# Two early tiles ahead of the second weight slab, and down weights kept resident through the last pass

## The diff under test

In the first unit the int32 load of slab 1 is issued after the loads of tiles 4 and 5; the first two tiles are normed together; tiles 4 and 5 get statistics and norm in hidden piece 0 and their transposes after piece 1; tiles 6 and 7 follow in pieces 2 and 3.

In the last pass (the property `last` holds for all four of its units) one buffer `wdr` holds all down weights, loaded once during the gu part of its first unit. The down products there have 512 output columns rather than 256, in blocks of 128 tokens, except the very last block, which stays in two halves. Between these units the transposes are by DMA rather than by TensorE.

```diff
+        return self.kind == "F" and self.s == 1 and self.ffn == 1
...
         by_pe = pv is None or pv.from_int or (pv.kind == "Q" and pv.g == 0) or (
-            pv.kind == "F" and not pv.shared and pv.G == 512)
+            pv.kind == "F" and not pv.shared and pv.G == 512 and not pv.last)
...
+    wdr = at("wdr", 110592, 24 * 1024, BF16)
...
-                if u.from_int and i == 3 and k == 15:
-                    for l in range(4, 8):
-                        transposes(e, u.t0 + l)
+                if u.from_int and i == 1 and k == 15:
+                    transposes(e, u.t0 + 4)
+                    transposes(e, u.t0 + 5)
+                if u.from_int and i == 3 and k == 10:
+                    transposes(e, u.t0 + 6)
+                if u.from_int and i == 3 and k == 13:
+                    transposes(e, u.t0 + 7)
...
+                    if u.last and i < 2:
+                        e.wait_ge(d_wr[i], 16 * 12)
...
+                if u.last and R < N_R - 1:
...
+                    inst = e.matmul(down_bank(u, R),
+                                    h[:, k * G + (i // 2) * 128: k * G + (i // 2 + 1) * 128],
+                                    wdr[:, o:o + 512], start=(k == 0), stop=(k == 23))
...
-            if u.from_int and what == "gu" and k == 13 and i == 3:
-                for l in range(4, 8):
-                    evacuate(e, u.t0 + l)
+            if u.from_int and what == "gu" and k == 13 and i in (1, 3):
+                evacuate(e, u.t0 + 3 + i)
+                evacuate(e, u.t0 + 4 + i)
...
-                if k == 2 and 1 <= i <= 4:
+                if k == 2 and i == 1:
+                    ln_norm(e, u.t0)
+                    ln_norm(e, u.t0 + 1)
+                if k == 2 and 3 <= i <= 4:
                     ln_norm(e, u.t0 + i - 1)
...
-                if u.from_int and k == 3 and 1 <= i <= 3:
-                    ln_stats(e, u.t0 + 3 + i + i // 3)
-                if u.from_int and i == 2 and k == 5:
-                    ln_norm(e, u.t0 + 4)
-                    ln_stats(e, u.t0 + 6)
-                    ln_norm(e, u.t0 + 5)
-                if u.from_int and i == 3 and k == 5:
-                    ln_norm(e, u.t0 + 6)
-                    ln_norm(e, u.t0 + 7)
+                if u.from_int and k == 3 and i in (0, 2):
+
+                    for l in (4 + i, 5 + i):
+                        ln_stats(e, u.t0 + l)
+                    for l in (4 + i, 5 + i):
+                        ln_norm(e, u.t0 + l)
...
-                    load_int_gu(1)
                 if k == 3 and 1 <= i <= 4:
                     x_load(e, u.t0 + i + 3)
+                if k == 4 and i == 2:
+                    load_int_gu(1)
...
+                if u.last and u.g == 0 and k == 10:
+                    if i == 0:
+
+                        e.wait_ge(s_pv, 1024)
+                        e.wait_ge(s_st, 1024)
+
+                    Q, h0 = i // 6, 4 * (i % 6)
+                    e.dma_start(wdr[:].rearrange("p (h o) -> p h o", h=24)
+                                [:, h0:h0 + 4, Q * 256:(Q + 1) * 256],
+                                wdT.ap()[Q].rearrange("p (h o) -> p h o", h=24)
+                                [:, h0:h0 + 4, :]).then_inc(d_wr[Q // 2], 16)
```

More of the change, by code:

```diff
@@ L67, with last @@
     R0: int = 0
+    @property
+    def last(self):
+        return self.kind == "F" and self.s == 1 and self.ffn == 1
     @property
@@ L312, in build_program @@
     d_wd = sems("d_wd", 2)
+    d_wr = sems("d_wr", 2)
     s_g = sem("s_g")
@@ L597, in ffn_pe @@
                 if k == 0:
-                    if tp == 0:
+                    if u.last and i < 2:
+                        e.wait_ge(d_wr[i], 16 * 12)
+                    if tp == 0 and not u.last:
                         if u.from_int:
@@ L613, in ffn_pe @@
                     transposes(e, nx.t0 + i - 1)
+                if u.last and R < N_R - 1:
+                    if i == 0 and k == 23:
+                        e.wait_ge(s_h, u.j0 + u.nu)
+                    o = k * 1024 + (i % 2) * 512
+                    inst = e.matmul(down_bank(u, R),
+                                    h[:, k * G + (i // 2) * 128: k * G + (i // 2 + 1) * 128],
+                                    wdr[:, o:o + 512], start=(k == 0), stop=(k == 23))
+                    if k == 23:
+                        inst.then_inc(s_dn, 1)
+                    yield
+                    continue
                 a = k // 12
                 out = down_half(u, R, a)
+                if u.last:
+                    for hc in (2 * (k % 12), 2 * (k % 12) + 1):
+                        o = hc * 1024 + 512 + a * 256
+                        inst = e.matmul(out, h[:, hc * G + 384: hc * G + 512], wdr[:, o:o + 256],
+                                        start=(hc == 0), stop=(hc == 23))
+                    if k == 11:
+                        inst.then_inc(s_dnl, 1)
+                    if k == 23:
+                        inst.then_inc(s_dn, 1)
+                    yield
+                    continue
                 for hc in (2 * (k % 12), 2 * (k % 12) + 1):
@@ L623, in ffn_pe @@
                                     start=(hc == 0), stop=(hc == 23))
-                if nx is None and i == u.nd - 1 and k == 11:
-                    inst.then_inc(s_dnl, 1)
                 if k == 23:
@@ L819, in load_quarter @@
             Q = u.Q0 + c
-            if (u.from_int and c < 4) or (c == 4 and (nx is None or nx.kind == "Q")):
+            if (u.from_int and c < 4) or u.last or (
+                    c == 4 and (nx is None or nx.kind == "Q" or nx.last)):
                 return
@@ L838, in load_residual @@
                 await_x2(e, u.s, u.row)
+            if u.last:
+                r0, c0 = u.row + d // 2 * 128, d % 2 * 512
+                e.dma_start(rb[:, sl * 512:(sl + 1) * 512], src[r0:r0 + 128, c0:c0 + 512]
+                            ).then_inc(d_r[sl], 16)
+                return
             e.dma_start(rb[:, sl * 512:(sl + 1) * 512].rearrange("p (a t) -> p a t", a=2),
@@ L937, in ffn_sp @@
                     R = N_R - 1
-                    r0, c0 = u.row + (u.tp - 1) * 256, 768
+                    r0, c0 = u.row + 384, 512
                     for a in range(2):
@@ L941, in ffn_sp @@
                         e.wait_ge(s_dol, a + 1)
-                        e.dma_start(target(u)[r0 + a * 128: r0 + (a + 1) * 128, c0:c0 + 256],
+                        e.dma_start(target(u)[r0:r0 + 128, c0 + a * 256: c0 + (a + 1) * 256],
                                     rb[:, o:o + 256]).then_inc(d_rol, 16)
@@ L955, in store @@
             e.wait_ge(s_do, R + 1)
+            if u.last:
+                r0, c0 = u.row + d // 2 * 128, d % 2 * 512
+                e.dma_start(dst[r0:r0 + 128, c0:c0 + 512], rb[:, sl * 512:(sl + 1) * 512]
+                            ).then_inc(d_ro[sl], 16)
+                return
             e.dma_start(dst[r0:r0 + 256, oq * 256:(oq + 1) * 256].rearrange(
```

## The program it belongs to

```python
x = x + 0.5 * ffn(layernorm(x), w_gate, w_up, w_down)
x = x + attention(layernorm(x) * ln_g + ln_b, Wq, bq, Wk, bk, Wv, bv)   # 16 heads of 64
x = x + 0.5 * ffn(layernorm(x), w_gate, w_up, w_down)

def ffn(x, w_gate, w_up, w_down):          # int32 weights, hidden 3072, times 1/127
    h = silu(x @ wg.T) * (x @ wu.T)
    return h @ wd.T
```

## Where the time went without the edit

| | before |
|---|---|
| time, median of 3 runs | 2996.92 us |
| profiled execution, its own time | 2997.47 us |
| span of the profile (slowest core) | 2995.9 us |
| TensorE (PE) busy | 2937.8 us, 98% |
| VectorE (DVE) busy | 1078.4 us, 36% |
| ScalarE (ACT) busy | 1403.0 us, 47% |
| chain that ended last | PE 91%, DVE 3%, issue 2%, DMA 2%, ACT 2% |
| mean granted TensorE clock, each core | 0.999 |
| bytes moved by DMA | 541.19 MB |

### One profiled run, no edit

One profiled execution on the slowest core, in us unless ns is written; L12 is line 12 of the kernel. 1 busy time (PEld: TensorE's weight loads), 2 busy tenths in 40 slices (PEclk: granted clock), 3 DMA queues, 4 the chain that ended last, 5 costly groups with the idle time before them and its releaser, 6 DMA issues.

```text
span 2995.9 us, 65786 instructions; the slowest of 8 cores (2989.0 to 2995.9 us)
## 1 busy us (share of the span) xinstructions
PE 2937.8 (98%) x24592; PEld 1647.6 (55%) x24874; DVE 1078.4 (36%) x1923; ACT 1403.0 (47%) x1549; POOL 316.7 (11%) x559
## 2 busy tenths in 40 slices
PE   7999999999999999999999999999999999999999
PEld 3458448544464464554654446446455465747556
DVE  4443122554433424424355443342442431313321
ACT  2110110223777777777722377777777772010110
POOL 2112001100011010110110001101011010101000
PEclk9999999999999999999999999999999999999999
DMA  7886658666364364463666736436446355646554
GB/s 249 281 296 219 151 166 241 190 184 207 112 189 154 128 180 149 149 210 102 191 199 199 208 112 188 155 127 172 158 148 203 111 175 188 225 161 222 180 182 163
DMA packets 227874, 541.19 MB, mean 181 GB/s; under 512 B 81200, under 2 KB 130608, under 8 KB 216304
## 3 DMA queue, kind: packets, MB, share of 16 engines
q1 hardware_dynamic: 205888, 461.72, 49.6%
q0 software_dynamic: 21680, 75.25, 7.2%
HBM read 443.56 MB, written 83.89 MB: 176 GB/s over the span
## 4 chain that ended last, share of the span: by engine, by line
PE 91%; DVE 3%; issue 2%; DMA 2%; ACT 2%; SPq 0%; DVEq 0%; ACTq 0%; POOL 0%; POOLq 0%
PE psS L581 21%; PE psF L581 20%; PE psF L620 11%; PE psV L620 11%; PE psV L1353 9%; PE psS L1336 9%; PE psS L1072 7%; PE psV L1087 2%; PE psS L1087 1%; ACT eb L1374 1%; DVE hsb L680 1%; DVE thb L672 0%; DMA bvb<-L_attn_bv 0%; DMA wint<-L_ffn_w_up 0%; PE psF L465 0%
## 5 line engine op out<-in xcount | busy, mean ns | idle before, releaser
L1374 ACT ACTIVATE eb<-psS,cb 128x1024 bf16<-128x1024 f32 x1024 | 1083.5, 1110 | 350.0 <-PE psS L1336 350.0
L1353 PEld LDWEIGHTS psV<-Vs,eb 128*128 128x128 bf16 x8192 | 341.4, 97 | 268.3 <-issue 188.0
L652 ACT ACTIVATE thb<-psS 128x512 f32<-128x512 f32 x192 | 114.6, 597 | 769.4 <-PE psS L581 764.7
L1353 PE MATMUL psV<-Vs,eb 128*128 128x65 bf16 x8192 | 410.0, 194 | 0.0
L581 PE MATMUL psF<-xnf,wus 128*128 128x512 bf16 x1466 | 394.8, 380 | 9.6 <-DVE hsb L680 5.8
L620 PE MATMUL psF<-wds,hsb 128*128 128x256 bf16 x3072 | 393.2, 273 | 0.0
L581 PE MATMUL psF<-xnf,wgs 128*128 128x512 bf16 x1430 | 386.3, 379 | 6.1
L581 PE MATMUL psS<-xnf,wgs 128*128 128x512 bf16 x1503 | 363.1, 382 | 5.9 <-ACT xnf L479 3.0
L581 PE MATMUL psS<-xnf,wus 128*128 128x512 bf16 x1505 | 361.3, 380 | 3.2 <-DVE hsb L680 1.6
L620 PE MATMUL psV<-wds,hsb 128*128 128x256 bf16 x3048 | 337.0, 273 | 0.0
L620 PEld LDWEIGHTS psV<-wds,hsb 128*128 128x128 bf16 x3048 | 297.3, 98 | 35.5
(11 more groups left out here) (104 smaller groups left out, 1789.6 us busy)
## 6 DMA issues: line engine op xcount, KB each, us to landing
wgs<-wgT SPq DMA_DIRECT2D x156, 512.0 KB, 3.7
wus<-wuT SPq DMA_DIRECT2D x156, 512.0 KB, 4.9
wds<-wdT SPq DMA_DIRECT2D x52, 1536.0 KB, 8.9
xb<-L_attn_x SPq DMA_DIRECT2D x32, 512.0 KB, 6.3
rb<-L_attn_x SPq DMA_DIRECT2D x64, 256.0 KB, 5.9
x1s<-rb POOLq DMA_DIRECT2D x64, 256.0 KB, 5.3
xb<-x1s SPq DMA_DIRECT2D x32, 512.0 KB, 6.3
wgs<-w SPq DMA_DIRECT2D x32, 512.0 KB, 6.4
```

Of the source, the lines that this page charges most:

```text
L652: e.activation(th, gate_bank(u, j), AF.Silu, scale=QS).then_inc(s_gc, 1)
L1353: inst = e.matmul(bank(psV, par)[:, qt * 65:(qt + 1) * 65], eb[:, (i % NE) * 1024 + par * 512 + qt * 128: (i % NE) * 1024 + par * 512 + (q ...
L1374: e.activation(eb[:, (i % NE) * 1024:(i % NE + 1) * 1024], psS[:, (i % 2) * 1024:(i % 2 + 1) * 1024], AF.Exp, bias=cb8[:, hp:hp + 1], scal ...
```

## Forecast, written ahead of the run

TensorE, at 98% of the span, was taken to bound the kernel. Gains of 7 (first unit), 5.4 (transposes) and 1.7 us (wider products) sum to 14.1 us of 2996.9, giving 2982.8 us, between 2978 and 2989.

## Timing with the edit

About level: a run takes 0.39% less time than it did.

The changed kernel takes 2985.37 us (median of five) beside 2998.21 us for the kernel before in the same comparison. Four of each kernel remain here, 2984.75 to 2988.71 us against 2995.52 to 2999.90 us: the ratio is 0.9961, 95% interval 0.9944 to 0.9978, so 0.39% faster or some 11.7 us.

A forecast was written before the change was run, and what follows sets the result against it.

The forecast's parts named there:

- 7.1 us from the last pass: Last pass: 5.4 us from transposes leaving TensorE at three of four unit boundaries plus 1.7 us from wider down products.
- 12 tiles no longer transposed by TensorE: Last pass, three of four unit boundaries: TensorE loses 12 tiles' transposes at 0.45 us each, 5.4 us gained.
- wider products: Last pass: two narrow down products cost 0.218 us, a wide one about 0.216 us; over 31 x 24, about 1.7 us.
- The DMA transposes were expected to hide: Last pass: they land in a median 5.4 us, the last issued some 13 us before the next unit.
- The strongest case for slower: Last pass's first unit: 24 loads delay twelve slabs some 1.5 us each, 18 us in all, about 3001 us; slower 0.03.
- the term for the start: First unit: earlier loads, norms and transposes of tiles 4 to 7 gain about 7 us, between 4 and 9.
- The 10.6 us: First unit, first slab products to tenth hidden piece: TensorE time lost beyond 168 products (36.3 us) and four transposes (1.8 us).
- some 3.6 us of 10.6 us: First unit, loss that stays: about 1.5 us behind the fourth slab's load, and a short wait for the later second slab.

## Looking back

### Why the prediction was right in the whole and too high in one term

The forecast was 2982.8 us, 14.1 us less: 7 us from the first unit and 7.1 us from the last pass. Measured are 2985.37 us and a ratio of 0.9961, about 11.7 us less.

**Main cause.** Three things on TensorE's own path: transposes taken out of the last pass (some 5 us), wider down products there (some 2 us), and less standing in the first unit (4.5 us). By means over the eight cores the last pass fell from 505.4 to 498.3 us, and it began at 2479.5 us in place of 2484.0 us. With the first unit's edits alone the pass began at 2479.4 us and lasted 505.3 us; with the last pass's edits alone it began at 2483.9 us and lasted 498.2 us. So the two gains, 4.5 and 7.1 us, are separate and add up.

**Last pass: right, term by term.** The forecast put 5.4 us on 12 tiles no longer transposed by TensorE and 1.7 us on wider products. With TensorE's transposes put back alone, the pass took 504.1 us, 5.8 us more; with the products halved alone, 500.4 us, 2.1 us more. In the down parts of the four units alone, where no weight slab is waited for, these are 5.3 and 2.0 us. The width counts because a product of 512 columns takes 215.8 ns and two of 256 take 218.3 ns. The Trainium skill, "TensorE: Matmul & The Clock Gate", section "Wait — 56ns, not 53.3ns?", gives a fixed time of about 2.5 ns to each product at full clock; the trace agrees, with 2.5 ns. The DMA transposes were expected to hide, and did: they land in a median 4.5 us, and no unit of the pass waits for one. That the sum of 7.1 us was met to a tenth is partly luck. The down parts won some 0.5 us more than these two (7.8 us in all; on three cores of the kernel before TensorE waited there 0.3 to 0.9 us), and 0.7 us was lost at weight slabs, as follows; neither was in the sum.

**The other side came, but small.** The strongest case for slower was that the 24 loads of the down weights would make the first unit's weight slabs of the pass late, by 18 us in all. Those slabs did land later on the slowest core:

```profile
wgs<-wgT SPq DMA_DIRECT2D x11, 512.0 KB, 4.6
wus<-wuT SPq DMA_DIRECT2D x11, 512.0 KB, 5.6
```

One core of the kernel before showed 3.6 and 4.5 us, another 3.8 and 5.0 us. Before, TensorE waited for no slab in that unit on any core; in the changed kernel it waited on five, for at most 1.2 us, and the unit's gate and up products took 0.7 us longer as a mean of the cores. The slabs are loaded one ahead, and one is worked on for some 6.9 us, so most of the delay stayed hidden.

**First unit: the mechanism right, its size too high.** The step that failed is the term for the start. The forecast counted 10.6 us that TensorE loses there, from its first product to the end of the wait behind the fourth slab, and let 7 us of them come back. It was 4.5 us, still inside the 4 to 9 us given with it.

- The 10.6 us were read from core 4, the slowest. From its first product to the seventh hidden piece it took 31.4 us and it waited 1.6 us behind the fourth slab; the means of the eight cores are 31.0 us and 1.0 us. By them 9.6 us were lost. An even gain over all cores is worth the mean.
- The first products are slow in both kernels and the change does not touch that: the first two pieces took 8.9 us before and 8.8 us after (means), where 32 products at 0.216 us are 6.9 us. Some 1.9 us are lost in either. The first products start 0.427 us apart, as products did at a granted clock of 0.50.
- A new wait was overlooked. With the first two tiles normed together, VectorE stands until GpSimd has the second tile's factor:

```profile
11.19 0.81 DVE L455 TENSOR_SCALAR xnt<-xb,mvb,rsb 128x1024 bf16<-128x1024 f32 x1 [0.90 <-POOL rsb L420]
```

  This is core 2 of the changed kernel; before, VectorE took the third tile's statistics in that time. All kernels with the paired norms start the first hidden product at 19.4 to 19.7 us, also those with the old order of loads or of work; the two without start it at 18.3 and 18.7 us.
- The second slab, now loaded behind tiles 4 and 5, is later than it was, and the cost goes on from engine to engine. On the slowest core (ScalarE's timeline of core 5):

```profile
28.75 1.91 ACT L675 ACTIVATE wus<-wint 128x2048 bf16<-128x2048 int32 x1 [2.29 <-DMA wint<-L_ffn_w_up]
30.57 0.58 ACT L688 ACTIVATE thb<-psS 128x512 f32<-128x512 f32 x1
```

  ScalarE waits 2.29 us for the slab's second half, so the second piece's activation comes at 30.57 us, VectorE takes tile 6 behind it, at 31.93 us, and TensorE starts the fifth piece at 39.87 us.

The means close the account. From the first product to the seventh piece the kernel before took 49.7 - 18.7 = 31.0 us, the changed one 45.5 - 19.6 = 25.9 us: 5.1 us. The later start takes 0.9 us back, and the wait behind the fourth slab is 0.8 us where it was 1.0 us. That leaves the 4.5 us to within rounding. In the forecast's terms, of the 9.6 us 4.2 us stay, where it had some 3.6 us of 10.6 us: 1.9 us in the first products, 0.8 us behind the fourth slab and some 1.5 us at the second slab and the transposes; and 0.9 us of later start came on top. Of the 5.1 us won from the first product to the seventh piece, 2.0 us are the clock: the fifth and sixth pieces took 8.9 us before and 6.9 us after, at a granted clock of 1.00 that had been 0.50 after TensorE's long stand.

**Both halves of the first unit's edits are needed.** With slab 1 loaded first again the last pass began at 2485.2 us, with the old order of work at 2487.1 us, both later than the 2484.0 us before. New work on an old order of loads made VectorE wait 7 us (core 4) for a tile ahead of the multiplications that end the first two pieces; old work on a new order of loads kept TensorE's waits in one stretch and the lower clock behind it, with 9.0 us for the fifth and sixth pieces.

### What to carry to other kernels

Where TensorE is busy nearly all the time, the sum of what leaves its own queue (transposes, the fixed time of each product) forecast the gain here to a fraction of a us, as long as what takes over lands with time to spare. A gain at a start, where loads, two helper engines and the clock hang together, should be read from the mean of all cores and not from the slowest, less what the start costs in any case. When loads are put in another order, the work of the engines that take them has to move with them: each half alone lost 1.2 and 3.1 us here against the kernel before.

### What the hardware showed that was not expected

- The waits are split by core. In the kernel before, TensorE stood 0.7 to 2.3 us behind the fourth slab on five cores and not at all on three; in the changed kernel 1.3 to 1.8 us on four and not at all on four.
- The granted clock is a large part of what a stand costs: 2.0 of the 5.1 us won. It fell in the kernel before, with the old order of work and, on five cores, with slab 1 loaded first, each time after TensorE had waited at its transposes, and on one core of the kernel before once more, at 68.0 us, after 2.2 us of waiting behind the fourth slab; in the changed kernel, with shorter waits between products, it stayed up.
- A granted clock of 1.00 in the profile can mean that there is no record. On core 4 of the kernel before, a window from 20 to 23 us reads 1.00, yet the first eight products took 3.57 us, seven at a granted 0.50 took 3.19 us, and eight at full rate 1.89 us:

```profile
19.82 3.57 PE L581 MATMUL psS<-xnf,wgs 128*128 128x512 bf16 x8 [1.26 <-ACT xnf L479]
...
41.81 3.19 PE L581 MATMUL psS<-xnf,wgs 128*128 128x512 bf16 x7 [1.75 <-ACT xnf L479]
...
49.49 1.89 PE L581 MATMUL psS<-xnf,wus 128*128 128x512 bf16 x8
```

  The trace's clock records of this core begin at 23.41 us. Until then its products start 427 ns apart, as they do again from 41.8 to 46.9 us at 0.50, and 216 ns apart from 23.7 us on. So by their spacing the first products ran at the lower level too, where the window reads 1.00. On the other cores of both kernels the records begin at 20.8 to 24.5 us, and the spacing changes with them.
